# Cross attention and an RWKV block on eight cores: first loads by input halves, a bias product in two pieces, and new engine orders

## Chip, cores, metric

The kernel runs on one Trainium2 chip, on all 8 of its NeuronCores. Every core runs the same program on its own eighth of the batch, and the cores exchange nothing. The metric is the device time of the slowest core, in microseconds (us), of one launch.

## What is computed

Two layers, one behind the other, on 64 sequences of 64 tokens with 256 channels. The first is a cross attention with 16 heads: the tokens are the queries, and the context and the tokens together are the 128 keys of each sequence.

```python
h = concat([ctx, x], axis=1)
q = x @ q_w + q_b                  # 16 heads of 16 channels
k, v = split(h @ kv_w + kv_b)
attn = softmax(mask(q @ k.T / 16))
y = rmsnorm((attn @ v) @ out_w + out_b + x) * postnorm_w
x = gelu(y @ mlp_w1 + b1) @ mlp_w2 + b2 + x
```

The second is an RWKV block:

```python
xa = layernorm(x);  sx = shift(xa) - xa
xxx = tanh((xa + sx*maa_x) @ maa_w1)          # five mixes of 32
xk, xw, xv, xr, xg = xa + sx*(maa + xxx @ maa_w2)
w = exp(-exp(td + tanh(xw @ td_w1) @ td_w2))
r, k, v, g = xr @ Wr.T, xk @ Wk.T, xv @ Wv.T, silu(xg @ Wg.T)
s = k*v + w*s;  out = r . (u*k*v + s)         # scan over 64 tokens, 32 heads of 8
x1 = x + (groupnorm(out) * g) @ Wo.T
xc = layernorm(x1);  sx2 = shift(xc) - xc
rr = sigmoid((xc + sx2*maa_r) @ Wfr.T)        # the channel mix
kk = relu((xc + sx2*maa_k) @ Wfk.T) ** 2
x = x1 + rr * (kk @ Wfv.T)
```

## The kernel before

A core holds 8 sequences, in two groups of four. Channels lie on the partitions, in two halves of 128, and a group has 256 token columns and 512 key columns. The whole kernel is unrolled into named pieces, each with its group: `0:q` is the product of q for group 0, `1:va1` the second half of the attention's value product for group 1. Five tables of such names (`PE_ORDER`, `ACT_ORDER`, `DVE_ORDER`, `POOL_ORDER`, `SP_ORDER`) give each engine's instructions in order, written out by hand; each engine runs its table strictly in order. `BANKS` gives each product its PSUM bank. A product that reuses a bank waits until the one before it there is freed, so a change in one table or in `BANKS` moves waits on other engines too. `WARM` puts a number of 512-column products of ones ahead of a piece on TensorE; their result isn't used, and they are written to the bank of the piece that follows.

The pieces that the change and the prediction speak of:

- **Loads.** `h` brings a group's context and tokens (512 KB), `load_weights` one part of the weight array `w_sb` by the table `W_PARTS`. Parts 0 and 4 (q's and k's columns, 256 KB each) are issued on ScalarE's queue ahead of everything else, part 5 (v's) on SyncE's queue as `loadv`. `loado` (1280 KB: the attention's output weights and the first MLP matrix), `loadw` (1024 KB: the second MLP matrix), `loadr` (1504 KB) and `loadf` (768 KB: the channel mix) follow on SyncE's queue, with `loadx` (the vectors, `vec`, 29 KB) and `loadc` (constant matrices, 320 KB).
- **Attention.** `q`, `k0`, `k1`, `v0`, `v1` are projections of four products of 256 columns or two of 512 (L445, L470, L477). ScalarE moves them out of PSUM as `qt`, `kt0`, `kt1`, `vv0`, `vv1`. `sc0` and `sc1` are the scores (L511, and the mask at L515), four units of heads each. For each unit VectorE takes the maximum (`mx`), ScalarE the exponential (`ex`), VectorE the reciprocal (`in`), GpSimd scales (`pn`), TensorE transposes (`tr`, L525), and `pt` copies to SBUF. `va0` and `va1` (L537) multiply with v, `o` (L445) with the output weights.
- **Weight folds.** `bias` (L487, four one-column products) and `bias2` (L497, eight of them) make bias vectors on TensorE. On VectorE `fold0` waits for `loado`, scales the first MLP matrix, and reads `bias`; `fold1` waits for `loadr` and `loadf`; `fold2`, `fold4` follow it; `fold3` reads `bias2`.
- **RWKV.** `maa` and `xp` make the five mixes, `tm` (VectorE) and `xm` (GpSimd) their inputs, `V td1 K R G` the products, `vb` the value rows for the state, `kv` and `st` (VectorE, L1096 and L1103) the scan, `rs` (GpSimd) and `ga` (TensorE) its readout. `e1` and `decay` on ScalarE make the decay that the first `st` waits for; `mean0`, `var0`, `lnr0`, `nm0`, `z` are the layer norm ahead of `maa`.

The wait of the projections, at L468:

```python
if piece in ("q", "k0", "k1", "v0", "v1"):
    pe.wait_ge(ld_w[{"q": 0, "k": 4, "v": 5}[piece[0]]].sem, 16)
    wait(pe, h_in[g], g, 16)
```

Of the kernel before, what the change touches and what calls it, by code (L numbers as in the profile page):

```python
# [1272 lines left out]
```

## Time and profile before

| | us |
|---|---|
| median of 3 runs (lowest, highest) | 161.92 (161.58, 162.32) |
| the profiled execution | 162.41 |
| span of its slowest core, core 1 | 160.6 |
| spans of its eight cores | 158.8 to 160.6 |
| TensorE busy on core 1 | 144.0 (90%) |
| VectorE, ScalarE, GpSimd busy | 97.9, 97.0, 51.9 |

The span runs from the first to the last instruction of a core; the 1.8 us between it and the execution's own time lie outside what the profile shows. The profile's page has a picture of the span in 40 slices of 4.0 us, one digit a slice for the busy tenths of each engine, the granted TensorE clock in tenths of its full speed, and what the DMA engines moved. Matmuls on fp32 are recorded as two instructions each, so that a piece with four products has eight records.

### The profile page before, as it was taken

What the parts mean: (1) busy time and instruction counts of PE and PEld (TensorE: products, weight loads), DVE (VectorE), ACT (ScalarE), POOL (GpSimd) and SP (SyncE); (2) the same over time, 40 slices, a digit from 0 to 9 for tenths busy, and PEclk for the clock granted to TensorE, in tenths of its full rate; (3) what the DMA queues carried; (4) which work ended last, traced back from release to release, by engine and by line L of the source; (5) the groups of instructions that cost most, each with busy time, mean ns of one, the idle gap of its engine ahead of it and who ended that gap; (6) DMA issues with size and microseconds to landing.
All of it is one profiled execution on the core that took longest, in us unless ns stands there. A gap on an engine that the chain in (4) does not pass through costs nothing.

```text
span 160.6 us, 2942 instructions; the slowest of 8 cores (158.8 to 160.6 us)
## 1 busy us (share of the span) xinstructions
PE 144.0 (90%) x1050; PEld 105.9 (66%) x1050; DVE 97.9 (61%) x212; ACT 97.0 (60%) x295; POOL 51.9 (32%) x53
## 2 busy tenths in 40 slices
...
GB/s 135 203 295 317 321 318 267 66 4 0 6 0 0 0 6 0 0 0 4 0 0 0 0 0 0 4 0 0 0 0 2 4 2 0 2 0 35 35 0 65
DMA packets 4726, 8.40 MB, mean 52 GB/s; under 512 B 1316, under 2 KB 3300, under 8 KB 4584
## 3 DMA queue, kind: packets, MB, share of 16 engines
...
q14 instruction: 6, 0.05, 0.1%
...
## 4 chain that ended last, share of the span: by engine, by line
PE 54%; DVE 20%; ACT 10%; issue 7%; DMA 4%; POOL 2%; DVEq 0%; ACTq 0%; POOLq 0%
PE psum L445 20%; PE psum L564 7%; DVE st L1103 5%; PE psum L470 4%; DMA w_sb<-W 4%; PE psum L477 3%; PE psum L525 3%; PE psum L511 3%; DVE psum L1096 3%; PE psum L647 2%; PE psum L537 2%; ACT probs L758 2%; DVE hid L919 2%; ACT L725 1%; PE psum L595 1%
## 5 line engine op out<-in xcount | busy, mean ns | idle before, releaser
L1164 POOL TENSOR_TENSOR probs<-probs,rsum 128x512 f32<-128x512 f32 x16 | 16.9, 1066 | 35.9 <-DVE rsum L975 35.9
L758 ACT ACTIVATE probs<-psum,neg_max 128x128 f32<-128x128 f32 x64 | 22.9, 409 | 2.1 <-DVE neg_max L970 2.1
L1174 POOL TENSOR_TENSOR xm<-tmp,xs 128x512 f32<-128x512 f32 x10 | 11.8, 1195 | 34.0 <-DVE tmp L1084 34.0
L1193 POOL TENSOR_TENSOR rs<-st,rr 128x512 f32<-128x512 f32 x16 | 19.9, 1266 | 7.9 <-DVE st L1103 7.8
L1103 DVE TENSOR_TENSOR_SCAN st<-decay,psum 128x512 f32<-128x512 f32 x16 | 19.0, 1207 | 0.7 <-ACT decay L846 0.7
L758 ACT ACTIVATION_READ_ACCUMULATOR probs<-psum,neg_max 128x1 f32 x64 | 15.9, 249 | 0.0
L445 PE MATMUL psum<-y,w_sb 128*128 128x256 f32 x64 | 15.1, 382 | 0.7 <-issue 0.7
L445 PE MATMUL psum<-xm,w_sb 128*128 128x256 f32 x64 | 15.3, 387 | 0.5 <-POOL xm L1174 0.4
L564 PE MATMUL psum<-hid,w_sb 128*128 128x256 f32 x64 | 15.3, 384 | 0.0
L725 ACT ACT_TABLE_LOAD x11 | 14.1, 1283 | 0.2
L445 PEld LDWEIGHTS psum<-xm,w_sb 128*128 128x128 f32 x64 | 11.7, 190 | 3.1 <-POOL xm L1174 1.3
L970 DVE TENSOR_REDUCE neg_max<-psum 128x4 f32<-128x512 f32 x16 | 10.3, 678 | 5.6 <-PE psum L515 5.6
L445 PEld LDWEIGHTS psum<-y,w_sb 128*128 128x128 f32 x64 | 11.8, 190 | 2.7 <-issue 0.9
L564 PEld LDWEIGHTS psum<-hid,w_sb 128*128 128x128 f32 x64 | 11.9, 190 | 2.0 <-issue 0.4
L455 PE MATMUL psum<-ones_bf 128*128 128x512 bf16 x30 | 9.2, 460 | 2.9 <-DVE st L1103 1.9
L1096 DVE TENSOR_TENSOR psum<-psum,kk 128x504 f32<-128x504 f32 x16 | 10.1, 682 | 2.1 <-ACT psum L857 2.0
L1084 DVE SCALAR_TENSOR_TENSOR tmp<-psum,vec,sx 128x256 f32<-128x256 f32 x16 | 6.8, 476 | 6.3 <-PE psum L595 5.8
L525 PE MATMUL psum<-mats,probs 128*128 128x128 f32 x64 | 9.4, 277 | 0.2 <-POOL probs L1164 0.2
L525 PEld LDWEIGHTS psum<-mats,probs 128*128 128x128 f32 x64 | 7.7, 145 | 2.9 <-issue 2.1
L791 ACT ACTIVATE hid<-psum,vec 128x256 f32<-128x256 f32 x16 | 6.7, 475 | 3.7 <-PE psum L445 2.3
L975 DVE RECIPROCAL rsum<-sums 128x4 f32<-128x4 f32 x16 | 2.5, 172 | 10.5 <-ACT probs L758 10.5
L445 PE MATMUL psum<-hid,w_sb 128*128 128x128 f32 x64 | 8.1, 280 | 0.9 <-DVE hid L919 0.7
...
## 6 DMA issues: line engine op xcount, KB each, us to landing
...
h_sb<-hT SPq DMA_DIRECT2D x2, 512.0 KB, 6.5
w_sb<-W SPq DMA_DIRECT2D x1, 1024.0 KB, 9.9
w_sb<-W SPq DMA_DIRECT2D x1, 768.0 KB, 17.4
w_sb<-W ACTq DMA_DIRECT2D x2, 256.0 KB, 7.2
maa_sb<-MAA SPq DMA_DIRECT2D x1, 512.0 KB, 15.8
...
```

The source lines that it names most:

```text
L445: last = mm(to[:, n * width:(n + 1) * width], w(name, k, m * P, m * P + P), rhs[k], start=(k == 0), stop=(k == 1))
L455: mm(to, ones_bf[:, :], ones_bf[:, :].unsqueeze(1).broadcast_to([P, 4, P]), start=True, stop=True)
L525: last = nc.tensor.transpose(to[:, n * P:(n + 1) * P], probs[:, u % PROBS, n, :], mat("ident"))
L564: last = mm(to[:, m * T:(m + 1) * T], w2_sb[:, 2 * n + i, m * P:(m + 1) * P], hid[:, n % 2, i, :], start=(n == 0 and i == 0 and m == 0), s ...
L725: sc.preload_act_table_set(sets[0])
L758: last = fn(probs[:, u % PROBS, n, :], bank(g, f"s{u}")[:, n * P:(n + 1) * P], ACT.Exp, bias=neg_max[:, u % PROBS, n:n + 1], accum_out=sum ...
L970: nc.vector.tensor_reduce(neg_max[:, u % PROBS, :], bank(g, f"s{u}").rearrange("p (n k) -> p n k", n=4), AX.X, ALU.max, negate=True).then_ ...
L1096: tt(states(g, n)[:, :, 1:S], states(g, n)[:, :, 1:S], batches(flat(kk[g]))[:, :, 0:S - 1], ALU.mult).then_inc(kv_made.sem, 1)
L1103: nc.vector.tensor_tensor_scan(st[:, n % STATES, :], decay[g][:, :, :, :].rearrange("p h b s -> p (h b s)"), bank(g, f"b{n}"), 0.0, ALU.mu ...
L1164: tt(probs[:, u % PROBS, :, :], probs[:, u % PROBS, :, :], rsum[:, u % PROBS, :].unsqueeze(2).broadcast_to([P, 4, KEYS]), ALU.mult).then_i ...
L1174: tt(xm[:, k % XM, :, :].rearrange("p h (b s) -> p (h b) s", b=GB), tmp[:, k % TMP, :, :].rearrange("p h (b s) -> p (h b) s", b=GB), xs[0] ...
L1193: tt(rs[:, (RH * g + n) % RS, :], st[:, n % STATES, :], flat(rr[g]), ALU.mult).then_inc(rs_made.sem, 1)
```

## The change

1. The columns of q, k and v become one part of the weight array. SyncE's queue starts with a new piece `first`: for each half of the input channels, it loads that half of group 0's h (256 KB) and of those weights (384 KB). ScalarE's queue issues no load any more, and group 1's h is loaded behind `loado`. New pieces `first0` and `first1` on TensorE take the place of group 0's `q` and `k0`: `first0` multiplies the first input half for both, `first1` accumulates the second. The other projections of group 0 wait for both halves.
2. `bias2` is cut in two pieces, `bias2` (Wfk) and `bias3` (Wfr), each with a bank of its own, and `fold3` in `fold3` and `fold5`. `sg` waits for `bias3`.
3. All five orders, the banks and the table of ones are new.

```diff
-W_PARTS = (("q", "q"), ("o", "w1"), ("maa1", "Wo"), ("Wfk", "Wfv"), ("k", "k"), ("v", "v"))
+W_PARTS = (("q", "v"), ("o", "w1"), ("maa1", "Wo"), ("Wfk", "Wfv"))
...
-PE_ORDER = """0:q 0:k1 0:k0 0:sc0 0:v1 0:v0 0:sc1 1:k1 0:tr1 1:q 0:tr0 1:k0 0:tr3 0:tr2 1:v0 0:tr4 0:tr5 0:bias 0:tr6 0:va0 0:tr7 1:v1 0:va1 1:sc0 0:bias2 0:o 1:tr0
+PE_ORDER = """0:first0 0:first1 0:k1 0:v1 0:sc0 0:sc1 0:bias 1:q 1:k0 0:tr0 0:tr1 1:k1 0:tr3 0:tr2 0:v0 1:v0 0:tr4 0:va0 0:tr5 1:sc0 0:tr6 0:bias3 0:tr7 0:bias2
+0:va1 1:tr0 0:sel 0:o 1:sc1 1:v1 0:rms 1:tr2 1:tr1 1:tr3 1:tr4 0:w3 0:w0 1:tr5 1:tr6 1:va0 1:tr7 0:w1 1:va1 0:w2 1:o 0:c0 0:c1 1:rms 0:c2 0:c3 1:w0
...
-SP_ORDER = """0:h 0:mask 0:loadx 0:loadc 1:s0 0:loadv 0:row1 1:h 0:loadw 0:loadr 0:loado 0:row0 0:loadm 0:loadf 0:s0 1:row1 1:row0 0:store1 0:store2 1:store1
-1:store2"""
-WARM = {(0, "q"): 17, (1, "maa"): 7, (0, "C1"): 5, (1, "cen1"): 1}
+SP_ORDER = """0:first 0:mask 0:loadc 0:loadx 0:loadw 0:loado 1:h 0:loadr 0:loadf 0:row1 0:loadm 0:s0 0:row0 1:s0 1:row0 1:row1 0:store1 0:store2 1:store1 1:store2"""
+WARM = {(0, "first0"): 14, (0, "bias"): 5, (0, "tr6"): 1, (0, "va1"): 1, (1, "maa"): 8, (1, "xp"): 3, (1, "V"): 3, (1, "coef"): 1, (1, "ga0"): 2, (0, "O1"): 2}
...
+                if piece == "first":
+                    lo, hi = W_COLS["q"][0], W_COLS["v"][1]
+                    for k in range(HALVES):
+                        sp.dma_start(h_sb[:, 0, k, :, :], hT[0, :, k, :, :]).then_inc(first_in[k].sem, 16)
+                        sp.dma_start(w_sb[:, k, lo:hi], W[:, k, lo:hi]).then_inc(first_in[k].sem, 16)
...
-                    pe.wait_ge(ld_w[{"q": 0, "k": 4, "v": 5}[piece[0]]].sem, 16)
-                    wait(pe, h_in[g], g, 16)
-                if piece == "q":
+                    h_ready(pe, g)
+                if piece in ("first0", "first1"):
+                    k = int(piece[-1])
+                    q_to, k_to = (opened(g, "q"), opened(g, "k0")) if k == 0 else (bank(g, "q"), bank(g, "k0"))
+                    pe.wait_ge(first_in[k].sem, 32)
+                    for m in range(HALVES):
+                        last = mm(q_to[:, m * T:(m + 1) * T], w("q", k, m * P, m * P + P), h_sb[:, g, k, :, S:KEYS], start=(k == 0 and m == 0), stop=(k == 1),
+                                  skip_group_check=True)
+                    if k == 1:
+                        last.then_inc(filled_by(g, "q"), 1)
+                    last = mm(k_to, w("k", k, 0, P), h_sb[:, g, k, :, :], start=(k == 0), stop=(k == 1))
+                    if k == 1:
+                        last.then_inc(filled_by(g, "k0"), 1)
+                elif piece == "q":
...
-            load_weights(sc, 0)
-            load_weights(sc, 4)
```

TensorE at the start of the program, before (`psum<-vec` products are the bias pieces; `mats,probs` the transposes):

```order
L455 MATMUL psum<-ones_bf 128x512 x17
L445 MATMUL psum<-h_sb,w_sb 128x256 x4
L470 MATMUL psum<-h_sb,w_sb 128x512 x4
L511 MATMUL psum<-kt,qt 128x128 x16
L515 MATMUL psum<-mask_b,ones_bf 128x4x64 x4
L477 MATMUL psum<-w_sb,h_sb 128x256 x8
L511 MATMUL psum<-kt,qt 128x128 x16
L515 MATMUL psum<-mask_b,ones_bf 128x4x64 x4
L470 MATMUL psum<-h_sb,w_sb 128x512 x2
L525 MATMUL psum<-mats,probs 128x128 x4
```

and the same place now:

```order
L466 MATMUL psum<-ones_bf 128x512 x14
L479 MATMUL psum<-h_sb,w_sb 128x256 x2
L483 MATMUL psum<-h_sb,w_sb 128x512
L479 MATMUL psum<-h_sb,w_sb 128x256 x2
L483 MATMUL psum<-h_sb,w_sb 128x512
L492 MATMUL psum<-h_sb,w_sb 128x512 x2
L499 MATMUL psum<-w_sb,h_sb 128x256 x4
L532 MATMUL psum<-kt,qt 128x128 x16
L536 MATMUL psum<-mask_b,ones_bf 128x4x64 x4
L532 MATMUL psum<-kt,qt 128x128 x16
L536 MATMUL psum<-mask_b,ones_bf 128x4x64 x4
L466 MATMUL psum<-ones_bf 128x512 x5
```

Both score pieces now stand behind four projections, v1 among them and v0 not; then come five ones, `bias` and the first projection of group 1 (`1:q`), whose rows follow the last one shown.

SyncE's queue ahead of the channel mix, before:

```order
L386 DMA h_sb<-hT 128x1024
L390 DMA mask_i<-maskT 4x512
L406 DMA vec<-VEC 128x58
L410 DMA mats<-MATS 128x640
L399 DMA s_sb<-s0T 128x64
L377 DMA w_sb<-W 128x2x256
L396 DMA st_sb<-stT 128x8
L386 DMA h_sb<-hT 128x1024
L414 DMA w_sb<-W 128x2048
L377 DMA w_sb<-W 128x2x1504
L377 DMA w_sb<-W 128x2x1280
```

and now (`W 128x2048` is the second MLP matrix):

```order
L396 DMA h_sb<-hT 128x512
L397 DMA w_sb<-W 128x768
L396 DMA h_sb<-hT 128x512
L397 DMA w_sb<-W 128x768
L403 DMA mask_i<-maskT 4x512
L421 DMA mats<-MATS 128x640
L419 DMA vec<-VEC 128x58
L425 DMA w_sb<-W 128x2048
L385 DMA w_sb<-W 128x2x1280
L399 DMA h_sb<-hT 128x1024
L385 DMA w_sb<-W 128x2x1504
L385 DMA w_sb<-W 128x2x768
```

The vectors, the constants and group 1's h moved behind larger loads; the channel mix weights (768) moved ahead of the small loads.

ScalarE where the scan of group 0 begins, before (`decay` is what the first scan waits for, `r_rs` the root of group 1's layer norm):

```order
L719 ACTIVATE kk<-psum 128x512
L857 ACTIVATE psum<-s_sb 128x8 x4
L725 ACT_TABLE_LOAD
L713 ACTIVATE r_rs<-psum,vec 128x256
L715 ACTIVATE r_rs<-r_rs 128x256
L840 ACTIVATE decay<-psum,vec 128x4x63 x2
L846 ACTIVATE decay<-decay 128x8x63
L826 ACTIVATE xs<-xn,vec 128x4x64 x2
```

and now:

```order
L738 ACTIVATE kk<-psum 128x512
L876 ACTIVATE psum<-s_sb 128x8 x4
L744 ACT_TABLE_LOAD
L859 ACTIVATE decay<-psum,vec 128x4x63 x2
L865 ACTIVATE decay<-decay 128x8x63
L819 ACTIVATE sq<-x_c 128x512
L738 ACTIVATE rr<-psum 128x512
L885 ACTIVATE gt<-psum 128x512
L744 ACT_TABLE_LOAD
L732 ACTIVATE r_rs<-psum,vec 128x256
L734 ACTIVATE r_rs<-r_rs 128x256
```

The decay of group 0 now goes ahead of group 1's root, which stands behind three more operations and a table load of its own.

## Rows read from the trace of the kernel before

**Rows 1.** Spans and granted clock by core

```profile
core 0: 158.8 us, clock 1.000
core 1: 160.6 us, clock 0.989
```

**Rows 2.** The page's DMA rate in 40 slices of 4.0 us, core 1

```profile
GB/s 135 203 295 317 321 318 267 66 4 0 6 0 0 0 6 0 0 0 4 0 0 0 0 0 0 4 0 0 0 0 2 4 2 0 2 0 35 35 0 65
```

**Rows 3.** Chain of waits, core 1: start us, us, what

```profile
22.68 1.73 PE psum L445 x8
24.41 0.44 PE psum L525 x4
...
37.37 1.88 PE psum L497 x16
```

**Rows 4.** Timeline of cores 0 and 1: first scores, last VectorE row

```profile
13.37 1.17 PE L511 MATMUL psum<-kt,qt 32*128 32x128 f32 x32 [1.04 <-ACT kt L745]
...
155.79 0.42 DVE L1145 TENSOR_TENSOR x<-x,sq 128x256 f32<-128x256 f32 x1
...
14.18 1.17 PE L511 MATMUL psum<-kt,qt 32*128 32x128 f32 x32 [1.04 <-ACT kt L745]
...
157.64 0.42 DVE L1145 TENSOR_TENSOR x<-x,sq 128x256 f32<-128x256 f32 x1
```

**Rows 5.** Windows, core 1: PE, PEld, DVE, ACT, POOL busy, clock, DMA share, GB/s

```profile
0.00:8.00 8.00, 6.21 (x18) 2.34 (x19) 0.00 (x0) 1.28 (x1) 1.05 (x9) 1.00 0.64 169
8.00:20.00 12.00, 10.96 (x100) 7.61 (x103) 3.57 (x10) 7.40 (x28) 1.18 (x2) 1.00 1.01 310
20.00:28.00 8.00, 8.00 (x48) 5.44 (x45) 4.17 (x10) 7.75 (x36) 4.26 (x5) 1.00 0.97 294
39.50:42.50 3.00, 3.00 (x8) 2.30 (x8) 1.71 (x7) 3.00 (x19) 1.72 (x2) 0.50 0.00 0
```

**Rows 6.** DMA issues, core 1: KB, us to landing

```profile
w_sb<-W ACTq DMA_DIRECT2D x2, 256.0 KB, 7.2
...
h_sb<-hT SPq DMA_DIRECT2D x1, 512.0 KB, 8.9
...
w_sb<-W SPq DMA_DIRECT2D x1, 1024.0 KB, 9.9
```

**Rows 7.** Timeline of core 1, opening

```profile
0.74 1.28 ACTq L377 DMA_DIRECT2D w_sb<-W  x2
...
0.99 5.91 PE L455 MATMUL psum<-ones_bf 128*128 128x512 bf16 x17 [0.99 <-POOL ones_bf L1153]
...
5.00 1.48 SPq L386 DMA_DIRECT2D h_sb<-hT  x1
6.52 0.72 SPq L414 DMA_DIRECT2D w_sb<-W  x1
...
9.66 0.36 DVE L924 TENSOR_SCALAR q_bias<-vec 128x2 f32<-128x2 f32 x2 [9.66 <-DMA vec<-VEC]
...
10.10 1.93 ACT L736 ACTIVATE qt<-psum,q_bias,vec 128x256 f32<-128x256 f32 x4 [6.77 <-DVE minus_b L925]
11.91 0.70 ACT L745 ACTIVATE kt<-psum,vec 128x512 f32<-128x512 f32 x1
```

**Rows 8.** Timeline of core 1, softmax, folds, start of the scan

```profile
16.18 0.37 ACT L758 ACTIVATE probs<-psum,neg_max 128x128 f32<-128x128 f32 x1 [1.88 <-DVE neg_max L970]
...
34.80 0.89 DVE L949 TENSOR_SCALAR w_sb<-w_sb 128x256 f32<-128x256 f32 x4
...
37.45 0.48 DVE L985 SCALAR_TENSOR_TENSOR attn<-psum,vec,o_even 128x256 f32<-128x256 f32 x1
...
89.06 0.70 PE L450 MATMUL psum<-hsum,mats 128*128 128x256 f32 x2
...
93.11 1.28 ACT L725 ACT_TABLE_LOAD   x1
...
96.74 1.22 DVE L1103 TENSOR_TENSOR_SCAN st<-decay,psum 128x512 f32<-128x512 f32 x1 [0.69 <-ACT decay L846]
```

More of the change, by code:

```diff
@@ L123 @@
-0:gw 1:V 1:K 1:tw 1:f0 1:f1 1:f2 1:f3 1:e1 1:decay 1:R 1:f4 1:f5 1:f6 0:gsq1 1:f7 1:G 0:gsq2 0:lng2 0:lng1 0:sq1 0:sq2 1:gw 0:lnr1 1:gsq1 1:gsq2
-1:lng1 0:lnr2 0:relu1 1:lng2 1:row1 0:sg1 0:relu2 0:sg2 1:sq1 1:lnr1 1:sq2 1:lnr2 1:sg1 1:relu1 1:relu2 1:sg2"""
-DVE_ORDER = """0:mask 0:mx0 0:mx1 0:mx2 0:in0 0:mx3 0:in1 0:mx4 0:mx5 0:in2 0:in3 0:mx6 0:mx7 0:pt0 0:in4 0:in5 0:pt2 0:in6 0:in7 0:fold0 0:pt6 0:pt4 0:fold1 0:fold2
-0:fold4 0:at0 1:mx0 0:at1 1:mx1 1:mx2 1:in0 0:fold3 1:mx3 1:in1 0:y 1:pt0 0:ysum 1:in2 1:mx4 1:mx5 1:mx6 0:yn 1:in3 1:pt2 1:mx7 1:in4 1:in5 1:in6
@@ L131 @@
-0:fin2 1:nm1 1:hv2 1:sx1 1:xr1 1:xk1 1:nm2 1:sx2 1:xk2 1:xr2 1:res1 1:res2 1:fin1 1:fin2"""
[11 rows of a table added]
+}
+PE_ORDER = """0:first0 0:first1 0:k1 0:v1 0:sc0 0:sc1 0:bias 1:q 1:k0 0:tr0 0:tr1 1:k1 0:tr3 0:tr2 0:v0 1:v0 0:tr4 0:va0 0:tr5 1:sc0 0:tr6 0:bias3 0:tr7 0:bias2
+0:va1 1:tr0 0:sel 0:o 1:sc1 1:v1 0:rms 1:tr2 1:tr1 1:tr3 1:tr4 0:w3 0:w0 1:tr5 1:tr6 1:va0 1:tr7 0:w1 1:va1 0:w2 1:o 0:c0 0:c1 1:rms 0:c2 0:c3 1:w0
+0:mean0 1:w1 1:c0 0:var0 1:c1 1:w2 1:w3 0:maa 1:c2 0:xp 0:x4 1:c3 0:V 0:td1 0:K 0:vb0 0:td2 1:mean0 0:R 0:G 1:var0 0:coef 0:vb1 1:maa 1:xp 1:V 1:x4
@@ new lines @@
+1:td1 0:ga0 1:K 1:vb0 1:td2 1:R 1:G 1:vb1 0:ga1 1:coef 0:cen1 0:cen2 0:gvar1 1:ga0 0:gvar2 0:O1 0:O2 0:C2 0:C1 1:ga1 0:var1 0:var2 1:cen1 1:cen2
+1:gvar1 1:gvar2 0:fr1 0:fk1 0:fr2 0:fk2 0:fv1 1:C1 1:C2 0:fv2 1:var1 1:O2 1:O1 1:var2 1:fr1 1:fk1 1:fk2 1:fv1 1:fr2 1:fv2"""
+ACT_ORDER = """0:kt0 0:qt 0:kt1 0:vv1 0:ex0 0:ex1 0:ex3 0:ex2 1:qt 0:ex4 0:ex5 1:kt1 0:pt3 0:pt1 0:ex7 0:vv0 0:ex6 1:kt0 0:row0 0:ev0 0:pt5 0:row1 1:ex0 0:pt7 1:ex1
+0:ev1 1:vv0 1:ex2 0:sel 1:ex3 0:ysq 1:ex4 1:vv1 0:lna 1:pt3 1:ex5 1:ex6 1:ex7 1:pt1 1:ev0 1:pt5 1:pt7 0:ge1 1:ev1 0:ge0 1:ysq 0:ge2 0:ge3 1:lna 1:ge0
@@ new lines @@
+0:sq0 1:ge1 0:lnr0 0:sh0 1:ge2 1:ge3 1:row0 0:th 0:tw 0:V 0:K 0:f0 0:f1 0:f2 0:f3 0:e1 0:decay 1:sq0 0:R 0:G 1:lnr0 0:f4 0:f5 0:f6 0:f7 1:sh0 0:gw
+1:th 1:V 1:tw 1:K 1:f0 1:f1 1:f2 1:f3 1:e1 1:decay 1:R 1:f4 1:f5 1:f6 1:f7 0:gsq1 1:G 0:gsq2 0:lng1 0:lng2 1:gw 0:sq1 0:sq2 0:lnr1 1:gsq1 1:gsq2
+0:lnr2 1:lng2 1:lng1 1:row1 0:relu1 0:sg1 0:relu2 0:sg2 1:sq1 1:lnr1 1:sq2 1:lnr2 1:sg1 1:relu1 1:relu2 1:sg2"""
+DVE_ORDER = """0:mask 0:mx0 0:mx1 0:mx2 0:in0 0:mx3 0:mx4 0:in1 0:fold0 0:in2 0:in3 0:mx5 0:pt0 0:mx6 0:in4 0:mx7 0:fold1 0:fold2 0:fold4 0:pt2 0:in5 0:in6 0:in7
@@ new lines @@
+0:pt4 0:at0 1:mx0 0:pt6 1:mx1 1:in0 1:mx2 1:mx3 1:in1 0:at1 0:fold3 1:pt0 0:fold5 1:in2 0:y 1:mx4 0:ysum 1:in3 1:mx5 1:mx6 1:in4 1:mx7 0:yn 1:pt2
+1:in5 1:in6 1:in7 1:pt6 1:at0 1:pt4 1:at1 1:y 1:ysum 1:yn 0:x1 0:hm0 0:ct0 0:hv0 0:nm0 0:sx0 0:z 0:tm0 0:tm1 0:tm2 0:tm3 0:tm4 1:x1 1:hm0 0:kv0 0:kv1
+0:kv2 0:kv3 1:ct0 0:st0 1:hv0 0:st3 0:st2 0:gate 1:nm0 0:kv4 0:bonus 1:sx0 1:z 0:st1 0:kv5 0:kv6 0:kv7 1:tm0 0:st6 1:tm1 1:tm2 0:st7 1:tm3 0:st5 1:tm4
+0:st4 1:kv0 1:kv1 1:kv2 1:kv3 1:st0 1:st1 1:st2 1:st3 0:sum1 0:sum2 1:kv4 1:kv5 1:st4 1:kv6 1:st5 1:kv7 0:gn1 0:gn2 1:st7 0:og1 0:og2 1:st6 1:gate
@@ L320, in build @@
         fills, folded = Event("fills", 0), Event("folded", 0)
-        h_in = [Event(f"h_in{g}", 0) for g in range(GROUPS)]
+        h_in = Event("h_in1", 0)
+        first_in = [Event(f"first_in{k}", 0) for k in range(HALVES)]
         mask_in, blank = Event("mask_in", 0), Event("blank", 0)
@@ L373, in wait, with h_ready @@
             reach(eng, event.name, event.sem, g * event.n + k)
+        def h_ready(eng, g):
+            if g:
+                eng.wait_ge(h_in.sem, 16)
+            else:
+                for event in first_in:
+                    eng.wait_ge(event.sem, 32)
         def load_weights(eng, n):
```

46 lines of the change are left out of this document (17 added, 29 removed), and 22 rows, old and new, of the table BANKS.

## The prediction

> **What bounds the kernel now.** First come the spans by core [rows 1]: the metric is the slowest core, core 1, whose span of 160.6 us lies 1.8 us under the execution's own 162.41. Then the timelines of cores 0 and 1 side by side [rows 4]. The same program ran on both, so whatever differs is start and clock. Core 0 begins its first scores at 13.37, core 1 at 14.18, which is 0.81 later. Its last VectorE row comes 1.85 later. The other 1.04 us is the clock: core 0 was granted the full 2.4 GHz throughout, core 1 ran at 1.2 GHz through the window 39.5 to 42.5 [rows 1, 5]. What TensorE did ahead of that fall is in the chain [rows 3]: `bias2`, 16 records of one column, 1.88 us from 37.37. Two things follow for the sum. A microsecond lost or won in the opening reaches the end whole, and one fall of the clock costs 1.04.
>
> Last, the opening in the timeline [rows 7]: 17 products of ones run to 6.90, q starts at 7.71 when its weights land, and the first scores wait until 14.18 for the copies of k. From there the chain is mostly TensorE until the scan, in which VectorE carries it.
>
> **The opening's loads.** I count bytes in the order of SyncE's queue and read their landing from a curve of bytes moved. On core 1 that is 1.35 MB by 8.0, 5.07 by 20.0, 7.42 by 28.0 [rows 5]. Landing lags the curve. Group 1's h had 2.24 MB up to its end, which the curve reaches at 10.9, and landed at 5.00 + 8.9 = 13.9, a lag of 3.0. The second MLP matrix had 3.29 MB, curve 14.3, and landed at 6.52 + 9.9 = 16.4, a lag of 2.1 [rows 6, 7]. The late end for each load is therefore this curve plus 3.0. The early end takes the rate of 0.310 MB/us [rows 5] from the start: the first slice's 135 GB/s over 4.0 us is 0.54 MB [rows 2], 1.7 us of that rate, so it starts at 2.3; plus 2.1 lag. Now the loads:
>
> - Both first halves, 1.31 MB. Nearest are the two 256 KB loads on ScalarE's queue, whose median of 7.2 us from about 0.8 and 1.4 gives q at 7.7 and k at 8.9 [rows 6, 7]. I take 8.3, with 7.6 and 9.5 as ends.
> - `loado`, 4.04 MB: early 2.3 + 13.0 + 2.1 = 17.4, late 16.7 + 3.0 = 19.7.
> - Group 1's h, 4.56 MB: early 2.3 + 14.7 + 2.1 = 19.1, late 18.35 + 3.0 = 21.35. I take 19.6, near the early end, because the loads with short rows that share the first 8 us, when only 169 GB/s were moved [rows 5], now stand behind the first 1.31 MB.
> - `loadf`, 6.89 MB: early 26.6, late 26.2 + 3.0 = 29.2; I take 27.4.
>
> Moving q's and k's weights to SyncE's queue is priced at nothing. ScalarE's two issues took 1.28 us from 0.74, far ahead of its first work at 10.10 [rows 7]. The Trainium skill (DMA: Bandwidth & Descriptors, Issuing engines are not separate DMA queues) says the queues run on the same DMA engines, so that a second issuing engine saves only issue time; by that rule the sum stays the same.
>
> **The opening's work.** 14 ones instead of 17 end three products of 512 columns earlier; at 2.4 GHz that is 3 x 0.21 = 0.6, so at 6.3. A projection is 1.73 [rows 3]. `first0` runs 6.3 to 8.0. `first1` starts at 8.3 and fills q at 9.2, k0 at 10.0; k1 ends at 11.8, v1 at 13.5. ScalarE needs `vec`, which landed at 9.66 with about 0.5 MB ahead of it on its queue and has 1.66 MB now, in queue order; I expect it no later than 10. Then kt0 0.70, qt 1.93, kt1 0.70 [rows 7] end at 13.4, so the scores start at about 13.6, against 14.18, with v1 done besides. Two score pieces of 1.2 [rows 4] end at 16.1. The first exponentials began 2.0 after the scores [rows 4, 8], so at 15.6, and one unit is four such rows in 1.4: 17.0. There the bank of the ones and of `bias` is freed. Five ones, 1.1, fill a stretch that is idle anyway, and `bias`, half of 1.88 [rows 3], ends at 19.0. `1:q` then waits for its h until 19.6, and ends at 21.3. By then TensorE has made five projections, two scores and `bias`. Before, it had five projections and both scores at 20.3; 0.94 for `bias`, which stood later, gives 21.3. **Opening: 0.0**, from -0.5 (h at 19.1) to +1.8 (h at 21.35).
>
> The single ones ahead of `tr6` and `va1` lie where TensorE is busy: 2 x 0.21, **+0.4**. Splitting `bias2` changes no product: 0.
>
> VectorE's `fold1` now stands ahead of the copy `pt2` and the reciprocals `in5` to `in7`, all on the way to `va0`. From its landing at 27.4, `fold1` to `fold4` take 37.45 - 34.80 = 2.65 [rows 8] and the copy about 0.65: 30.7. TensorE is at `va0` at 21.3 + 4 x 1.73 + 5 x 0.44 [rows 3] = 30.4. **+0.2**, up to +1.9 when the load lands late. The fold itself was needed only by the MLP; it costs nothing while the load is early.
>
> **The clock.** The one-column stretch that preceded the fall is now two of 0.94 with a transpose between, and ones ahead of the first transpose and of `va1`. I take the fall as gone from the slowest core: **-1.0**. The ends are 0 (stays) and -1.0.
>
> **The scan's start.** `1:mean0` stood between `td1` and `K`, 0.70 of TensorE's time from 89.06 with its tail, some 0.5 without [rows 8]; K's input is ready, so `vb0` and the first `kv` come 0.5 earlier. The decay no longer waits for group 1's root and ends 0.9 earlier, which removes the 0.69 that VectorE idled ahead of its first scan [rows 8]. Both fall on VectorE, which carries the chain there: **-1.2**. Against that, group 1's root needs a table load of its own, 1.28 [rows 8], and `z` of group 1 waits for it. VectorE has scan work to fill that wait, so I count 0; if it does not, the term is +0.1 instead of -1.2. The other end is -1.5, with a shorter readout behind the last scans.
>
> **Sum.** 162.4 + 0.0 + 0.4 + 0.2 - 1.0 - 1.2 = **160.8**. The profiled execution lies 0.5 above the median of 161.92, and I leave the sum against it: the after's slowest core will vary in the same way. Against the median it is 1.1, or 0.7% faster. A difference within 0.5% (0.8 us) can't be told from none here, so faster means under 161.1 and slower over 162.7.
>
> **Rivals.**
>
> 1. *The clock falls as before* (0.19). For it: the two bias pieces together are the same 1.88, and projections are now farther from them than before. 160.8 + 1.0 = 161.8: no difference.
> 2. *Late loads: slower* (0.17). `1:q` stands at the head of TensorE's queue with everything behind it, and its h is now the tenth transfer instead of the eighth, with 4.56 MB instead of 2.24 to its end. At 21.35 it costs 1.8: 162.6 with the clock held, and 163.6 with the fall. It decides from 20.5 on if the fall stays, from 21.5 if not. For it: all lags measured here are 2.1 to 3.0. Against it: the short rows have left the front.
> 3. *Everything fits* (0.20): h at 19.1, no wait at `fold1`, ones in idle time, scan at -1.5. 160.8 - 0.5 - 0.6 - 0.3 = 159.4, faster.
> 4. *The halves do nothing* (0.06): all four first transfers share the same engines and land together, so `first0` too starts at 8.3 instead of 6.3. The scores then start 1.7 later, and `1:q` at 20.8 rather than 19.6: 162.0.
> 5. *The clock falls in the opening instead* (0.05). Between v1 and `1:q` TensorE has scores, a wait, five ones, one-column products and a wait, some 6 us without a projection. Before, a gap of 1.04 ahead of the scores [rows 4] brought no fall. Price 1.04: 161.8. The Trainium skill (TensorE: Matmul & The Clock Gate, HAM oscillation) describes exactly bursts of matmuls that drop to the half clock in waits for loads; it speaks against this place, and the trace has so far no such fall in the opening.
>
> **Numbers.** The forecast's own chance is 0.33. Over 0.5% faster: 0.21 of it, rival 3, 0.06 from the good tails of 1, 4 and 5: 0.47. Within 0.5%: 0.12 of the forecast, 0.14 of rival 1, 0.03 of the rest: 0.29. Slower: rival 2 and the bad tails of 1, 4 and 5: 0.24. The range goes from under rival 3 (158.7) to near rival 2's worse price (163.5). The forecast's own range is 160.0 to 161.7.
>
> **What will show it.** `first0` right behind the ones near 6.3 and `first1` at 8.3; scores at 13.6; `1:q` at 19.6, with h's landing as releaser; VectorE's wait ahead of `fold1` ending near 27.4; granted clock 1.00 between 30 and 45 on the slowest core; no VectorE idle ahead of the first scan, and group 1's `maa` no later relative to group 0's. The forecast is wrong if `1:q` starts after 20.5, if any slice shows half clock, or if `z` of group 1 comes over a microsecond later than the scan's start allows.

## The result and the profile after

The changed kernel takes 166.60 us (median; three of its four runs lie between 166.15 and 166.73), the kernel before 161.93: a ratio of 1.028, with an interval of 1.024 to 1.032. It is **slower by 2.8%**, where 0.7% faster was forecast and 163.5 was the end of the range. The profiled execution took 166.15 against 162.41, 3.74 more.

The spans by core come first, as in [rows 1]:

```profile
core 0: 164.1 us, clock 0.972
core 1: 162.8 us, clock 0.984
core 2: 163.1 us, clock 0.982
core 3: 162.2 us, clock 0.984
core 4: 163.3 us, clock 0.980
core 5: 161.9 us, clock 0.982
core 6: 163.4 us, clock 0.976
core 7: 163.5 us, clock 0.983
```

All eight cores are longer than the slowest of before, and none kept its clock. The windows of core 0 (columns as in [rows 5]) show where it was lowered:

```profile
15.00:19.70 4.70, 3.52 (x66) 2.56 (x58) 3.72 (x8) 3.42 (x20) 1.26 (x2) 0.81 0.96 331
20.00:23.40 3.40, 3.40 (x11) 2.77 (x11) 2.92 (x10) 1.98 (x12) 1.98 (x3) 0.51 0.97 323
24.00:30.00 6.00, 5.95 (x29) 3.82 (x28) 3.67 (x10) 5.84 (x23) 1.43 (x2) 1.00 0.58 175
...
129.30:132.70 3.40, 2.90 (x11) 0.44 (x11) 3.37 (x7) 0.61 (x2) 1.27 (x1) 0.50 0.01 2
```

The fall between 39.5 and 42.5 [rows 5] is gone on every core. In its place stand 0.81 from about 15 (all eight cores, for 5 to 15 us), half clock at 20 (cores 0 and 6) and half clock near 130 (cores 0 to 3). (These are shares of the full TensorE clock of 2.4 GHz: half clock is its lower level of 1.2 GHz, and 0.81 is a level between the two.)

TensorE's timeline in the opening of core 0, against [rows 4, 7]:

```profile
6.67 1.03 PE L479 MATMUL psum<-h_sb,w_sb 128*128 128x256 f32 x4
7.53 1.02 PE L483 MATMUL psum<-h_sb,w_sb 128*128 128x512 f32 x2
8.83 1.13 PE L479 MATMUL psum<-h_sb,w_sb 128*128 128x256 f32 x4 [0.28 <-DMA w_sb<-W]
...
14.19 1.22 PE L532 MATMUL psum<-kt,qt 32*128 32x128 f32 x32
...
17.93 1.47 PE L466 MATMUL psum<-ones_bf 128*128 128x512 bf16 x5 [1.18 <-ACT probs L777]
19.23 1.12 PE L509 MATMUL psum<-vec,w_sb 128*128 128x1 f32 x8
20.22 3.56 PE L456 MATMUL psum<-h_sb,w_sb 128*128 128x256 f32 x8
```

The halves work as written, with q and k0 right behind the ones. The scores start at 14.19, as on core 1 before. The last row, `1:q`, takes 3.56 at half clock; on cores 1 to 3, at full clock, it takes 1.97 to 1.99.

VectorE in the scan, same core (the first row is kv0 to kv3 of group 0, the second the first scan, now without the wait of 0.69 in [rows 8], the third kv0 to kv3 of group 1):

```profile
92.94 2.46 DVE L1117 TENSOR_TENSOR psum<-psum,kk 128x504 f32<-128x504 f32 x4 [1.14 <-ACT psum L876]
...
95.97 1.22 DVE L1124 TENSOR_TENSOR_SCAN st<-decay,psum 128x512 f32<-128x512 f32 x1
...
117.79 2.46 DVE L1117 TENSOR_TENSOR psum<-psum,kk 128x504 f32<-128x504 f32 x4 [1.32 <-ACT psum L876]
...
134.38 0.42 DVE L1148 TENSOR_TENSOR og<-gate,og 128x256 f32<-128x256 f32 x1 [1.59 <-ACT og L734]
134.84 0.42 DVE L1151 TENSOR_TENSOR og<-og,attn 128x256 f32<-128x256 f32 x1
135.18 1.21 DVE L1124 TENSOR_TENSOR_SCAN st<-decay,psum 128x512 f32<-128x512 f32 x1
...
161.14 0.42 DVE L1166 TENSOR_TENSOR x<-x,sq 128x256 f32<-128x256 f32 x1
```

og2 of group 0 waits 1.59 for the root of its variance, and the last scan of all, `1:st6`, stands behind it. GpSimd's timeline of core 0 shows what that costs:

```profile
98.59 1.26 POOL L1214 TENSOR_TENSOR rs<-st,rr 128x512 f32<-128x512 f32 x1
105.52 2.49 POOL L1214 TENSOR_TENSOR rs<-st,rr 128x512 f32<-128x512 f32 x2 [5.67 <-DVE st L1124]
...
136.54 2.50 POOL L1214 TENSOR_TENSOR rs<-st,rr 128x512 f32<-128x512 f32 x2 [5.54 <-DVE st L1124]
```

GpSimd stands 5.67 us in front of `0:rs1`, since `0:st1` was moved behind `z` of group 1. At the end two products with r, not one, lie behind the last scan, which ends at 136.39. In the kernel before (core 3) the last scan ended at 131.36, and one product was left then, the last of these four:

```profile
128.04 4.94 POOL L1193 TENSOR_TENSOR rs<-st,rr 128x512 f32<-128x512 f32 x4 [3.56 <-DVE st L1103]
```

**Where the time went.** All cores run the same program, so each stage (a stretch between two events that every kernel has) can be read on cores that held their clock in it. There its length repeats within 0.05. Stages are cut at the start of group 0's first scores, of its `maa` (80.23 on core 0; before, 79.71 on core 1) and at the end of the last VectorE row.

| us | before | changed |
|---|---|---|
| start of the scores, mean (slowest) of 8 cores | 13.57 (14.18) | 14.38 (15.08) |
| scores to maa, full clock | 64.45 | 64.01 |
| the same with its clock lowered | 65.2 to 65.5 | 64.35 to 67.00 |
| maa to kv0 of group 0 | 13.19 | 12.71 |
| maa to kv0 of group 1 | 36.67 | 37.55 |
| maa to the end of rs7 of group 0 | 37.44 | 41.35 |
| maa to the end of the last scan | 53.44 | 54.85 |
| maa to the end of rs7 of group 1 | 55.07 | 57.50 |
| maa to the end, full clock | 78.36 | 80.03 |
| maa to the end, half clock near 130 | - | 81.09 to 81.44 |

(Of kv0 it is the start that is meant. The 64.01 is from cores of the experiments e3_gvar, e4_st6 and e17_ga0 below, which share the changed opening; in the profile of the changed kernel itself every core had 0.81 there.) Core 1 before against core 0 after: the scores start equally; scores to maa +0.51, of which the vanished fall is -1.08, the order -0.44 and the new low clock +2.03; maa to the end +2.99, of which the orders are +1.68 and the half clock near 130 +1.31. That sums to 3.50, the difference of the spans. The +2.03 has two parts: cores 1 and 2, with the same 4.7 us of 0.81 and no half clock, took 64.35, so 0.34 goes with the 0.81 and 1.69 with the half clock from 20.0. Taken together, the changed orders made this core 1.24 longer, and the clock, one fall gone and others new, 2.26.

In some runs one die (four of the eight cores) has a lower clock whatever the kernel; the remaining run of the changed kernel (181.38) was one, and so were all of the kernel before beside e1_open to e4_st6 (166.3) and beside e19_read and e20_best (165.7), so these experiments are read by stage on cores at full clock.

### The profile page after: what moved, and what is told of

It reads as the page before. It is cut to its first block, busy times and chain, and to the rows that moved or that the text cites. A ratio compares the mean times of both kernels' runs of the same rounds, so it can differ in the third digit from the quotient of the medians.

```text
span 164.1 us, 2964 instructions; the slowest of 8 cores (161.9 to 164.1 us)
## 1 busy us (share of the span) xinstructions
PE 148.1 (90%) x1060; PEld 107.8 (66%) x1060; DVE 99.2 (60%) x212; ACT 98.8 (60%) x296; POOL 51.8 (32%) x53
## 4 chain that ended last, share of the span: by engine, by line
PE 67%; DVE 11%; ACT 7%; issue 5%; DMA 4%; POOL 2%; POOLq 1%; SPq 1%; DVEq 0%; ACTq 0%
PE psum L456 22%; PE psum L585 9%; PE psum L546 5%; PE psum L499 4%; DMA w_sb<-W 4%; PE psum L492 3%; DVE psum L1117 3%; PE psum L677 3%; PE psum L668 3%; PE psum L558 2%; DVE st L1124 2%; PE psum L466 2%; PE psum L532 2%; PE psum L461 1%; ACT L744 1%
## 5 line engine op out<-in xcount | busy, mean ns | idle before, releaser
L466 PE MATMUL psum<-ones_bf 128*128 128x512 bf16 x40 | 13.6, 478 | 4.3 <-ACT probs L777 1.2
L585 PEld LDWEIGHTS psum<-hid,w_sb 128*128 128x128 f32 x64 | 12.0, 190 | 1.9 <-issue 0.2
L466 PEld LDWEIGHTS psum<-ones_bf 128*128 128x128 bf16 x40 | 4.2, 117 | 12.2 <-issue 10.1
L456 PEld LDWEIGHTS psum<-hid,w_sb 128*128 128x128 f32 x64 | 7.6, 191 | 1.7 <-DVE hid L938 1.5
## 6 DMA issues: line engine op xcount, KB each, us to landing
w_sb<-W SPq DMA_DIRECT2D x1, 1504.0 KB, 17.1
w_sb<-W SPq DMA_DIRECT2D x1, 1280.0 KB, 12.5
```

The costliest lines, as they stand in the source:

```text
L456: last = mm(to[:, n * width:(n + 1) * width], w(name, k, m * P, m * P + P), rhs[k], start=(k == 0), stop=(k == 1))
L466: mm(to, ones_bf[:, :], ones_bf[:, :].unsqueeze(1).broadcast_to([P, 4, P]), start=True, stop=True)
L585: last = mm(to[:, m * T:(m + 1) * T], w2_sb[:, 2 * n + i, m * P:(m + 1) * P], hid[:, n % 2, i, :], start=(n == 0 and i == 0 and m == 0), s ...
```

## Experiments

All orders below are written as group:piece.

**Which part of the program: e1_open and e2_late.** At 0:maa both kernels have done the same pieces, so the orders can be exchanged there.

```diff
 e1_open: changed orders, banks and ones up to 0:maa, those of before from 0:maa on
 e2_late: the reverse
```

> The changed kernel up to group 0's maa (its loads, halves, split bias and orders), and the orders, banks and ones of the kernel before from there on. Theory A (the loss lies behind group 0's maa, in waits of the queues for each other in the scan): about 162, from 161.5 to 163, with the half clock in the opening still seen on some cores. Theory B (the loss is the half clock in the opening): 165 or more.

> The reverse: the kernel before up to group 0's maa, and the changed orders, banks and ones from there on. Theory A: 165 to 166.5, since kv of group 0 comes 0.5 earlier but the last product with r ends 3 to 4 later. Theory B: 161 to 162.

e1_open took 166.0 (before 166.3), e2_late 169.9. At full clock maa to the end was 78.44 in e1_open (before 78.36) and 80.04 in e2_late; on two more cores of e2_late the half clock near 130 made it 81.52 and 81.64. These are the first row of `maa` and VectorE's last row, on core 7 of e1_open and core 4 of e2_late:

```profile
78.27 1.03 PE L595 MATMUL psum<-z,w_sb 128*128 128x256 f32 x4
...
156.29 0.42 DVE L1157 TENSOR_TENSOR x<-x,sq 128x256 f32<-128x256 f32 x1
...
77.92 1.03 PE L574 MATMUL psum<-z,w_sb 128*128 128x256 f32 x4
...
157.53 0.42 DVE L1136 TENSOR_TENSOR x<-x,sq 128x256 f32<-128x256 f32 x1
```

The orders' loss lies behind 0:maa and needs nothing of the opening, as theory A has it. Theory B is not refuted by this: the four cores of e1_open that are read here had no low clock in the opening at all, while on core 0 of the changed kernel that clock is 2.03 of 3.50.

**Two waits in the scan: e3_gvar and e4_st6.**

```diff
 e3_gvar, TensorE:
-0:gvar1 1:ga0 0:gvar2 0:O1
+0:gvar1 0:gvar2 1:ga0 0:O1
 e4_st6, VectorE:
-1:st7 0:og1 0:og2 1:st6
+1:st7 1:st6 0:og1 0:og2
```

> The changed kernel with gvar2 of group 0 ahead of ga0 of group 1 on TensorE, as before, and nothing else. Theory A1 (gvar2 is held behind ga0, which waits for the bank that scan st5 frees; VectorE then waits 1.7 for og2 with the last scan behind it): the last scan comes 1.7 earlier, total 165.0, and the wait ahead of og2 is gone. Rival A2 (GpSimd's queue is the bound, since it does rs1 and rs2 of group 0 some 4 us later than before): no change, 166.5.

> The changed kernel with the last scan st6 of group 1 directly behind st7 on VectorE, ahead of og1 and og2 of group 0, and nothing else. Theory A1: st6 starts near 130 instead of 133.3 on a core without the late clock fall, the last product with r ends 3.4 earlier, and the total is 163 to 164. Rival A2 (GpSimd's queue is the bound): no change, 166.5. Rival A3 (the tail behind it is bound by group 0's og2, which doesn't move): about 165.5.

e3_gvar: 79.65 at full clock (cores 5 and 7), 0.38 less, not 1.7. The wait of 1.59 is mostly the half clock's; at full clock it is 0.29. e4_st6 brought rs7 of group 1 forward by 1.77 (55.73) and the end **back** by 2.5 (82.54). The timelines of VectorE and, in the last row, GpSimd, both core 7, show one reason:

```profile
132.21 0.40 DVE L1148 TENSOR_TENSOR og<-gate,og 128x256 f32<-128x256 f32 x1
132.65 1.37 DVE L1151 TENSOR_TENSOR og<-og,attn 128x256 f32<-128x256 f32 x1
133.94 1.48 DVE L1148 TENSOR_TENSOR og<-gate,og 128x256 f32<-128x256 f32 x1
...
132.44 2.70 POOL L1214 TENSOR_TENSOR rs<-st,rr 128x512 f32<-128x512 f32 x2 [2.26 <-DVE st L1124]
```

GpSimd had `rs6` and `rs7` under way from 132.44 to 135.14, and the same instructions that take 0.42 took 1.37 and 1.48. The other reason: O1 to C1 of group 0, which wait for og, stand on TensorE ahead of `1:ga1`, which so came 1.85 later than in the changed kernel. The clock has a small part at most: all eight cores of e4_st6 had half clock near 130, while the 80.03 it is compared with has none (with it, the changed kernel takes 81.09 to 81.44), but on core 7 the fall ended at 133.3, and TensorE waited for og after that, for 0.94 up to 134.07 and again for 0.71. A3, a tail bound by group 0's og, is the nearest, though even it had the sign wrong.

**GpSimd's order, the late clock, the bias, the halves.**

```diff
 e5_pool (on e1_open), GpSimd:
-0:rs3 0:rs4 1:xm0 1:xm1 1:xm2 0:rs5 0:rs6 1:xm3 0:rs7 1:xm4
+1:xm0 0:rs3 1:xm1 1:xm2 1:xm3 1:xm4 0:rs4 0:rs5 0:rs6 0:rs7
 e8_ones (on the changed kernel):
+WARM[0, "gvar1"] = 5
 e9_bias (on the changed kernel), TensorE, and WARM[0, "bias"] removed:
-0:sc1 0:bias 1:q 1:k0 0:tr0
+0:sc1 1:q 1:k0 0:bias 0:tr0
 e10_halves (on the kernel before): first0, first1 and 14 ones for q, k0 and 17; SyncE's changed order; kt0 ahead of kt1 on ScalarE
```

> The kernel of e1_open (changed up to group 0's maa, as before from there) with one thing more from the change: GpSimd's order, in which xm0 of group 1 stands ahead of rs3 of group 0, and rs4 to rs7 behind all of group 1's xm. Theory A2 (GpSimd's queue carries the loss): rs7 of group 0 ends 3 to 4 later than in e1_open, and the total on cores that keep their clock is 1 to 2.5 over e1_open's. Rival (VectorE and TensorE set the scan, GpSimd has slack): within 0.3 of e1_open.

> The changed kernel with five products of ones ahead of gvar1 of group 0, in a wait of 1.3, and nothing else. Theory C (the half clock near 130 is due to TensorE's gaps between G of group 1 and O1 of group 0): on most cores no half clock between 125 and 135, and maa of group 0 to the end takes 80.0 instead of 81.1 to 81.5. Rival (the fall comes of what stands later or earlier): the half clock is there as in the changed kernel, on four cores of eight.

> The changed kernel with bias behind k0 of group 1, and without the five products of ones ahead of it. 1:q then stands right behind the second score piece and waits only for its h. If h of group 1 lands by 17.5 (theory: the loads were never the bound, the wait for the first exponentials was), 1:q starts 2 to 3 earlier than in the changed kernel, at 17 to 18, and group 0's maa comes up to 2 earlier; if h lands at 19 to 20 as I had it, at 19 to 20, and nothing is won. Either way the scan's stages are unchanged, so the total is at best 2 under the changed kernel's.

> The kernel before with only the loads by input halves (the first two pieces of TensorE by halves, 14 ones, SyncE's new order); bias2 in one piece, all later orders and banks as before. Theory: the scores start within 0.5 of before, k1 of group 1 waits for h by less than 0.5, and the total is within 0.5 of before. Rival (the late h is what costs): k1 of group 1 waits over 1 us for h, the total is 1 to 2 over before.

e5_pool: ratio 1.045 (1.040 to 1.050). rs7 of group 0 moved from 37.45 to between 42.6 and 43.1, kv0 of group 1 from 36.7 to between 40.8 and 42.0, all eight cores fell to half clock near 110, and maa to the end took 82.6 to 83.8. The queue has no slack, but this order alone costs more than the change that it belongs to. Part of that comes of mixing orders: `xm3` waits 2.79 (core 7) for the input that VectorE's order of before makes last, with `rs4` to `rs7` behind it, and the half clock is in these times too. So e5_pool doesn't give the price of GpSimd's order inside the change.

e8_ones: no half clock between 125 and 135 on any core, and maa to the end 80.03 to 80.07 on all eight. Theory C is shown. The ratio was 1.025 (1.020 to 1.031), which can't be told from 1.028: the low clock in the opening stayed, and the slowest core, core 2, had 0.81 there for 15 us (scores to maa 65.84). Core 0's window of the old fall:

```profile
130.00:135.00 5.00, 4.56 (x27) 2.10 (x26) 4.64 (x10) 1.78 (x4) 1.28 (x1) 1.00 0.01 2
```

e9_bias: ratio 1.045 (1.040 to 1.050). All eight cores fell to half clock in the opening. Core 2, TensorE:

```profile
18.94 3.78 PE L456 MATMUL psum<-h_sb,w_sb 128*128 128x256 f32 x8 [3.10 <-DMA h_sb<-hT]
```

On cores 0, 2, 3 and 4 `1:q` waits so for h, which lands at 18.9 to 20.9. On the other four it waits 2.6 to 2.8 for the second exponentials, whose bank it takes. Two releasers stand equally late, so the five ones and `bias` fill a stretch that is idle anyway, and they mostly keep the clock (half clock at 20 on two of eight cores with them, on all eight without).

e10_halves: ratio 1.090, but for a reason of my own making. ScalarE's timeline, core 0:

```profile
27.86 0.49 ACT L825 ACTIVATE xs<-st_sb,minus_b 128x4 f32<-128x4 f32 x2 [13.57 <-DMA st_sb<-stT]
```

`row1` stands early in ScalarE's order of before, and its load had moved behind the weights. So e10_halves says nothing on the halves.

**Scans in order, halves again, the early K alone, two ones.**

```diff
 e11_scans (on e8_ones), GpSimd's order of before, banks exchanged to match, VectorE:
-0:st0 .. 0:st3 .. 0:st2 .. 0:st1 .. 0:st6 .. 0:st7 .. 0:st5 .. 0:st4
+0:st0 .. 0:st1 .. 0:st2 .. 0:st3 .. 0:st4 .. 0:st5 .. 0:st6 .. 0:st7
 e13_halves (on e10_halves), SyncE: 0:first, then the order of before
 e14_k (on the kernel before), TensorE:
-0:td1 1:mean0 0:K 0:vb0 1:var0 0:td2 0:G 0:R 0:vb1
+0:td1 0:K 0:vb0 0:td2 1:mean0 0:R 0:G 1:var0 0:vb1
  and on ScalarE decay ahead of group 1's root, on VectorE 1:ct0 to 1:z behind the first kv and scans
 e15_two (on the kernel before):
+WARM[0, "tr6"] = 1; WARM[0, "va1"] = 1
```

> The kernel of e8_ones (the changed one with five ones ahead of gvar1) with group 0's scans on VectorE in the order in which GpSimd takes them (st0, st1, st2, st3, st4 to st7 in the places of st0, st3, st2, st1, st6, st7, st5, st4, their banks exchanged to match), and with GpSimd's order of before. Theory A2 (the scans' order and GpSimd's order, which held rs1 for 5.7 us behind st1 and rs4 behind st4, made group 0's readout late, and so og of group 0 and the last scans of group 1): rs7 of group 0 ends 3 or more earlier (38 behind maa instead of 41.3), og1 and og2 stand clear of GpSimd's products, and maa to the end takes 78 to 79 instead of 80.0. Rival A4 (group 1's K, vb0 and the ones on TensorE set it, not the readout): 79.7 or more.

> Like e10_halves (the kernel before, with the first loads by input halves), but the rest of SyncE's queue in the order of before, since in e10_halves ScalarE stood 13.6 us in front of its softmax in row1, waiting for a load that had moved behind the weights. Theory: no such wait; the scores start 0 to 1 later than before (the first halves land as in the changed kernel, at 8.5 to 9.6 for the second), and the total is 0 to 1 over before's. Also to be seen: whether a granted clock of 0.81 shows up from 14 on, as it does with the changed opening on 8 of 8 cores; I expect none, since TensorE works and waits here as before.

> The kernel before with only the part of the change that brought kv of group 0 0.5 earlier: mean0 and var0 of group 1 behind K, vb0 and td2 of group 0 on TensorE; decay ahead of group 1's root on ScalarE; ct0 to z of group 1 behind the first kv and scans on VectorE. GpSimd's order as before. If that part is good by itself, as I predicted (theory P): kv0 at 12.7 behind maa instead of 13.2, maa to the end 77.2 to 77.9, total 0.5 to 1.2 under before. Rival: it is given back by z of group 1 and by vb1, which now waits for the bank of var0: kv0 of group 1 no earlier, total within 0.5 of before or above.

> The kernel before with one product of ones ahead of tr6 and one ahead of va1 of group 0 (the change's own), and nothing else. If these two products are what keeps the clock up between 38 and 43 (theory), no half clock there on any core, and the total is 0.3 to 0.8 under before. Rival (they do nothing for the clock; the split of bias2 or the order does): half clock on most cores as before, and 0.2 to 0.4 slower.

e11_scans: ratio 1.055 (1.042 to 1.069); kv0 of group 1 fell back to 41.5 or later and the end to 84.0 or later, on cores that all had half clock near 111. The expectation failed: `0:rs4` ahead of `1:xm0` held `tm2`, which needs the buffer that xm0 empties.

e13_halves: ratio 1.005 (1.000 to 1.009), stages as before. Six cores start their scores at 12.5 to 14.7, but cores 1 and 7 at 16.6 and 17.1, since TensorE waited 2.11 and 2.93 for the second half; both had half clock from 10.8 on. Core 7, TensorE:

```profile
10.87 2.08 PE L470 MATMUL psum<-h_sb,w_sb 128*128 128x256 f32 x4 [2.93 <-DMA w_sb<-W]
```

e14_k: ratio 1.025 (1.018 to 1.032). kv0 of group 0 came at 12.71, as wanted, and everything after it about 3.1 later, 81.4 at full clock. Core 3, TensorE:

```profile
93.12 0.67 PE L450 MATMUL psum<-hsum,mats 128*128 128x256 f32 x2 [2.19 <-ACT decay L840]
...
99.81 1.13 PE L647 MATMUL psum<-vr,sel 32*128 32x504 f32 x8 [2.13 <-ACT r_rs L713]
```

With the banks of before, `mean0` of group 1 now waits for a bank of td2, and vb1 for that of var0. z of group 1 ends at 26.8 behind maa instead of 23.8, and kv0 of group 1 comes 3.05 later: group 1's chain carries the stage, and the 0.48 of group 0 reaches nothing. The 2.19 belongs to my edit; in the changed kernel z ends at 24.1, 0.3 later than before.

e15_two: its timed runs gave no ratio. In its profile scores to maa is 64.45 on six cores, the same as without the ones, and the fall near 39 is on two cores, against six before. Its slowest span is 159.5, against 160.6. The two ones cost nothing. That they help the clock shows over more profiles: with the opening of before (the kernel before, e2_late, e12_copy, e14_k) the fall is on 3 to 6 of eight cores, 18 of 32 in all, and with the two ones (e15_two, e20_best) on 2 of 16.

**A copy of the kernel before, and three waits undone: e12_copy, e16_last, e17_ga0, e18_all.**

```diff
 e16_last (on e8_ones), VectorE, banks b6 and b7 of group 1 exchanged:
-1:st7 0:og1 0:og2 1:st6
+1:st6 0:og1 0:og2 1:st7
 e17_ga0 (on e8_ones), TensorE:
-0:ga0 1:K 1:vb0
+1:K 1:vb0 0:ga0
 e18_all: both, and e3_gvar's edit
```

> The kernel before, unchanged, for its profile on the chip and in the minutes of the three that follow. Theory D (the granted clock of 0.81 in the opening comes with the changed opening): none here between 12 and 30, while the next three show it. Rival (it is a state of the chip at that time, whatever runs): here too, or in none of the four. Time within 0.3% of the kernel before.

> The kernel of e8_ones with st6 and st7 of group 1 exchanged on VectorE (and their banks), so that only one product with r, not two, stands behind the last scan. Theory E (of the 2.4 by which the last product with r ended later than before, 1.0 to 1.2 is that second product): rs7 ends 1.2 earlier, 56.3 behind maa; ga1 of group 1 then waits for C1 of group 0 on TensorE, so maa to the end takes 79.2 instead of 80.0. Rival (the tail is bound by group 0's pieces on TensorE): 80.0 as before.

> The kernel of e8_ones with ga0 of group 0 behind K and vb0 of group 1 on TensorE. Theory F (ga0 stands in front of K, which is 1.5 later than before and of which 0.7 is ga0): kv0 of group 1 comes 0.7 earlier, 36.9 behind maa instead of 37.56, and maa to the end takes 79.3. Rival (GpSimd's xm2 or a bank holds K): kv0 at 37.4 or later, 79.9 to 80.1.

> e16_last and e17_ga0 together, and gvar2 of group 0 ahead of ga0 of group 1 as in e3_gvar. If the three waits are what the late orders cost, their gains add: 80.0 - 0.8 - 0.7 - 0.4 = 78.1 behind maa, the level of before (78.4). If they lie on one chain that is bound elsewhere: 79 or more.

e12_copy: 1.001; 0.81 in the opening on four of eight cores, for 3.3 to 8.1 us. In the same minutes the three kernels with the changed opening show it on 22 of 24 cores, mostly for 5 to 15 us. Neither theory is whole, and e11_scans, with the changed opening, shows it on no core.

e16_last (1.021): rs7 of group 1 at 56.73, 0.77 earlier; the end at 80.41, 0.38 **later**. og1 now ran against a product of GpSimd, 1.80 instead of 0.86. e17_ga0 (1.019): kv0 of group 1 at 36.90, 0.65 earlier (0.7 was expected), but the end only 0.15 earlier. Core 7, VectorE, shows the wait that replaced it:

```profile
115.05 2.46 DVE L1108 TENSOR_TENSOR psum<-psum,kk 128x504 f32<-128x504 f32 x4 [0.67 <-ACT psum L867]
117.90 2.33 DVE L1115 TENSOR_TENSOR_SCAN st<-decay,psum 128x512 f32<-128x512 f32 x2 [0.39 <-ACT decay L856]
```

e18_all (1.018): 80.28. The gains did not add. The ratios of these three, 1.018 to 1.021, can't be told from each other or from e8_ones.

**Group 0's readout given back: e19_read and e20_best.**

```diff
 e19_read (on e17_ga0, ones ahead of gvar1 removed), group 0's scans as in e11_scans
 GpSimd:
+0:rs3 1:xm0 1:xm1 1:xm2 0:rs4 1:xm3 0:rs5 1:xm4 0:rs6 0:rs7
 TensorE:
+0:ga1 1:vb1 0:cen1 0:cen2 0:gvar1 0:gvar2 1:ga0 1:coef
 VectorE, from 1:kv0:
+1:st0 1:st1 1:st2 0:sum1 0:sum2 1:st3 0:gn1 1:kv4 1:kv5 0:gn2 1:st5 0:og1 0:og2 1:st4 1:kv6 1:kv7 1:st6 1:st7
 e20_best: those late orders behind the opening of before, with e15_two's ones
```

> The kernel of e17_ga0 with the readout of group 0 given back its place: group 0's scans in the order in which GpSimd takes them, rs3 ahead of group 1's xm0 and rs4 to rs6 between its xm, ga1 of group 0 ahead of vb1 of group 1, coef of group 1 behind gvar2 and ga0, and og1 and og2 of group 0 five scan places earlier, as before; gvar1, gvar2 and the last two scans' banks exchanged for it, and the five ones ahead of gvar1 taken out. Theory G (the 1.5 that e16 to e18 did not give back hangs on group 0's readout: rs7 ends 41.35 behind maa in all of them, 37.44 before, and og1, og2 come 4 later): rs7 at 39 or under, og1 and og2 by 49.5, maa to the end 77.7 to 78.6, against 79.9. Rival (group 1's chain, which starts its kv at 36.9, bounds the end anyway): 79.5 or more.

> The late orders of e19_read behind the opening of the kernel before, with one product of ones ahead of tr6 and of va1. The opening takes 64.45 from the first scores to maa and keeps its clock on most cores (e15_two). If e19_read's late part takes 77.7 to 78.6, this is 0 to 1 faster than before (161.0 to 162); if 79.5, it is 1 slower.

e19_read took 168.2 and e20_best 168.3, beside 165.7 of before. In both og1 came at 49.5 as expected, rs7 of group 0 only at 40.4 instead of 39, and the end at 80.5 (e20_best: core 3). Theory G falls as far as it rests on og; its condition on rs7 was not met. VectorE waits elsewhere instead (core 1):

```profile
126.22 0.43 DVE L1133 TENSOR_TENSOR gate<-psum,gate 128x256 f32<-128x256 f32 x1 [1.34 <-ACT og L882]
```

From kv0 of group 1 to the last scan VectorE has about 17 us of work in every one of these orders. Before it does it without a wait (36.68 to 53.45); after, with 0.5 of waits; in e19_read with 1.8.

## Why the prediction was wrong

The forecast was a change of -1.6 (162.4 to 160.8), and the profiled execution changed by +3.74. Two terms failed by about 3 us each: the scan's start, in its mechanism (2.9), and the clock, in its size and sign (3.3).

**The opening, 0.0.** Right in its mechanism, except that the scores came later instead of earlier (13.6 taken; 14.38 in the mean). The second half started at 8.83 on core 0, from 7.9 to 9.6 over the cores (8.3 taken, 9.5 the late end). h of group 1 landed at 18.9 to 20.9 where e9_bias shows it (19.6 taken, 21.35 the late end). `1:q` started at 20.22, from 19.5 to 21.2 (19.6), behind the ones that wait for the first exponentials and `bias` instead of its load, since the scores ended 0.6 later and the ones took 1.47, not 1.1. At full clock the opening is 0.8 later at the scores (mean of eight cores) and 0.44 shorter behind them: +0.4. On core 0, where the scores start with those of core 1 before, it is -0.4.

**The single ones, +0.4.** Measured 0.0 in e15_two, on the kernel before. I priced them as if TensorE's time there reached the end; it did not.

**fold1, +0.2.** The load landed at 28.06 on core 1 (27.4) and the fold ended at 30.73 (30.7). va0 started at 32.00 behind TensorE's own work: 0.

**The clock, -1.0: one of the two steps that failed.** The fall at 39 went, worth 1.08. But the term counted one fall alone, with ends of -1.0 and 0, and gave new falls no price in the sum; the trace of before could show only the falls of its own order. On the slowest core the clock came to +2.26. Half clock in the opening cost 1.69: this was rival 5, at a chance of 0.05 and a price of 1.04. The 0.81 cost 0.34 there, and 1.7 to 2.1 on cores that had it for 15 us; it was in no rival. Half clock near 130 cost 1.31 and was in no rival either; e8_ones shows that TensorE's waits there bring it. The half clock at 20 comes with the changed opening: ten of the twelve profiles with it have such a fall, on one to three cores (on all eight in e9_bias), and none of the six with the opening of before. But how much of the 0.81 is the change's stays open, as the kernel before drew it too in e12_copy. One of the conditions I had named for being wrong, a slice at half clock, was met.

**The scan's start, -1.2: the step whose mechanism failed.** Its two observations came true: kv of group 0 came 0.48 earlier, and the first scan waited for nothing. The error was to let both reach the end because VectorE "carries the chain there". e14_k shows that group 1's z sets the pace of that stage, and z came 0.32 later than before, not earlier. And I followed the orders only up to that point. What the rest of them did in the profile of after is +2.43 at the last product with r: kv0 of group 1 0.88 later, 0.53 more of waits between it and the last scan, and 1.02 for a second product behind that scan. Of the 0.88, ga0 of group 0 directly in front of group 1's K is 0.65 (e17_ga0); before, ga0 stood ahead of K too, but farther up, between two waits of TensorE. The tail gives back 0.76; no run shows how. My worst end for this term was +0.1; it was +1.67. Rival 2, my slower case, was not what happened: in e9_bias, with the same loads, h landed by 20.9.

**What stays open.** Which of the late moves is to blame, and what brings the 0.81. Each one undone moved its own place as read and the end by 0.38 less to 2.5 more, so the 1.67 belongs to the late orders as a whole; no mixed order came out faster than the kernel before. Not run: ones for the clock on the kernel before in more places than e15_two.
